# Moving small pieces of an attention pipeline: division ahead of the residual, two uses of a PSUM bank behind the scores, and the statistics of one group a group earlier

## What was changed

VectorE divides before it adds the residual. On TensorE the second turning of the output (step 2) and the second keys (step 5) go behind the scores of their steps; on ScalarE the copy of the position scores goes ahead of the copies of these two. The statistics of the second group of rows are taken one group earlier, in tiles of their own (`mv1`, `rs1`).

```diff
@@ VectorE, round_
-                            if earlier and b == 0:
-                                residual(g - 1, 1 - s, 0)
                             if more_2 and b in (1, 2):
                                 norm_h(g + 2, s, b - 1)
-                            if earlier and b == 4:
-                                residual(g - 1, 1 - s, 1)
                             if more_2 and b in (6, 7):
                                 norm_y(g + 2, b - 6)
                             if b:
                                 divide(g, b - 1)
                             elif earlier:
                                 divide(g - 1, GB - 1)
+                            if earlier and b in (0, 4):
+                                residual(g - 1, 1 - s, b // 4)
...
+                                if b == 6:
+                                    moments_again(1)
                             if isinstance(g, int) and g == NG - 1:
-                                if b == 2:
-                                    moments_again(1)
-                                if b == 5:
+                                if b == 1:
                                     second_norm(1)
@@ TensorE, round_
-                            if earlier and b == 2:
-                                turn_o(g - 1, 1)
...
-                            if more and b == 5:
-                                keys(g + 1, 1)
...
                                 content_alone(later(g, s, b + 2), g * (2 * PAIR * GB) + (2 * PAIR * (GB - AHEAD) + PAIR * (b + 1 - (GB - AHEAD)) + AT_START))
+                            if earlier and b == 2:
+                                turn_o(g - 1, 1)
+                            if more and b == 5:
+                                keys(g + 1, 1)
                             weighted(g, s, b)
@@ ScalarE, round_
                             exponentials(g, b)
...
+                            if b in (2, 5) and (b + AHEAD < GB or more):
+                                copy_f(*later(g, s, b + AHEAD))
                             if earlier and b == 2:
                                 copy_o(g - 1, 1)
...
-                            if b + AHEAD < GB or more:
+                            if b not in (2, 5) and (b + AHEAD < GB or more):
                                 copy_f(*later(g, s, b + AHEAD))
@@ DMA queue, round_: the second group of rows and its factors earlier
+                                if b == 7:
+                                    rows_again(1)        # group NG - 3, was NG - 2, b == 6
...
-                                if b == 7:
+                                if b == 5:
                                     put_factors(1)       # group NG - 1
@@ GpSimd, round_
-                            if isinstance(g, int) and g == NG - 2 and b in (3, 5):
+                            if isinstance(g, int) and g == NG - 2 and b in (3, 5, 7):
                                 powers_again((b - 3) // 2)
-                            if isinstance(g, int) and g == NG - 1 and b in (4, 6):
-                                powers_again(2 + (b - 4) // 2)
+                            if isinstance(g, int) and g == NG - 1 and b == 3:
+                                powers_again(3)
```

More of the change, by code:

```diff
@@ L574, in build @@
         mv3 = sb("mv3", [128, GB, 2])
+        mv1 = sb("mv3b", [128, GB, 2])
+        rs1 = sb("rs3b", [128, 2, GB])
         pw3 = sb("pw3", [128, 2, GB])
@@ L761, in put_factors @@
                         sp.wait_ge(s_po3, 2 * k + 2)
-                        sp.dma_start(c_dram[k % 2, :, :], rs3[:, 1, :]).then_inc(s_cp, 16)
+                        sp.dma_start(c_dram[k, :, :], (rs3, rs1)[k][:, 1, :]).then_inc(s_cp, 16)
                     def get_factors(k):
@@ L807, in round_ @@
                                     expert_folded(b - 3)
-                                if b == 6:
-                                    rows_again(1)
                             if b + AHEAD < GB or before(g, NG - 1):
@@ L872, in powers_again @@
                         pool.wait_ge(s_pi3, i + 1)
-                        if i == 3:
-                            pool.wait_ge(s_cp, 16)
-                        pool.tensor_tensor(rs3[:, i % 2, :], pw3[:, i % 2, :], mhalf[:, :], ALU.pow).then_inc(s_po3, 1)
+                        pool.tensor_tensor((rs3, rs1)[i // 2][:, i % 2, :], pw3[:, i % 2, :], mhalf[:, :], ALU.pow).then_inc(s_po3, 1)
                     powers(0, 0)
@@ L1353, in moments_again @@
                         v.wait_ge(s_hn[k], 16)
+                        found = (mv3, mv1)[k]
                         for b in range(GB):
@@ L1358, in moments_again @@
                         for b in range(GB):
-                            last = v.bn_aggr(mv3[:, b, :], st3[:, b, :])
+                            last = v.bn_aggr(found[:, b, :], st3[:, b, :])
                         link_again(last)
-                        v.tensor_scalar(pw3[:, 0, :], mv3[:, :, 1], 1e-5, None, ALU.add).then_inc(s_pi3, 1)
+                        if k:
+                            v.wait_ge(s_po3, 2 * k)
+                        v.tensor_scalar(pw3[:, 0, :], found[:, :, 1], 1e-5, None, ALU.add).then_inc(s_pi3, 1)
                     def second_norm(k):
                         v.wait_ge(s_po3, 2 * k + 1)
-                        link_again(v.tensor_tensor(rr3[:, 0, :], mv3[:, :, 1], rs3[:, 0, :], ALU.mult))
-                        link_again(v.tensor_tensor(rr3[:, 1, :], rr3[:, 0, :], rs3[:, 0, :], ALU.mult))
+                        found, first = (mv3, mv1)[k], (rs3, rs1)[k]
+                        link_again(v.tensor_tensor(rr3[:, 0, :], found[:, :, 1], first[:, 0, :], ALU.mult))
+                        link_again(v.tensor_tensor(rr3[:, 1, :], rr3[:, 0, :], first[:, 0, :], ALU.mult))
                         v.tensor_scalar(pw3[:, 1, :], rr3[:, 1, :], 1e-5, None, ALU.add).then_inc(s_pi3, 1)
@@ L1663, in moments, with first_norm @@
                         v.tensor_scalar(pw3[:, 1, :], rr3[:, 1, :], 1e-5, None, ALU.add).then_inc(s_pi3, 1)
-                    def first_norm(k, s):
+                    def first_norm(k, s, found, first):
                         v.wait_ge(s_tp, k)
                         for b in range(GB):
-                            last = v.tensor_scalar(XF[:, b, :], Hn[s][:, b, :], mv3[:, b, 0:1], rs3[:, 0, b:b + 1], ALU.subtract, ALU.mult)
+                            last = v.tensor_scalar(XF[:, b, :], Hn[s][:, b, :], found[:, b, 0:1], first[:, 0, b:b + 1], ALU.subtract, ALU.mult)
                         last.then_inc(s_nf, 1)
@@ L1690, in _ @@
                     attended(0, 0)
-                    first_norm(1, 1)
+                    first_norm(1, 1, mv1, rs1)
                     pre = 2 * NORM_STEPS
@@ L1704, in step @@
                         if not last_two:
-                            first_norm(k + 2, s)
+                            first_norm(k + 2, s, mv3, rs3)
                         if more:
```

## The computation

```python
h = alignment_gradient(x, y)                      # 128 x 128 x 128
# attention on layer_norm(h), 8 heads of 16
ac = jnp.einsum('bhqd,bhkd->bhqk', q + u, k)      # content
bd = rel_shift(jnp.einsum('bhqd,khd->bhqk', q + v, p))   # position
attn = jax.nn.softmax((ac + bd) / jnp.sqrt(16.), axis=-1)
out = jnp.einsum('bhqk,bhkd->bqhd', attn, v)
h = h + out @ W_out.T + b_out
h = h + feed_forward(layer_norm(h))               # its own layer norm, twice in all
```

## Where the time went without the edit

| | |
|---|---|
| median of 3 runs | 1440.14 us (1439.57 to 1442.39) |
| profiled execution, its time | 1438.92 us |
| profiled execution, its span | 1437.1 us |
| busy in the span: TensorE, VectorE, ScalarE, GpSimd | 77%, 74%, 51%, 33% |
| score additions of the attention (first and last maximum) | 495.8 to 1130.1 us |
| one group of 8 steps (from one projection of a second half, at 800.58 us, to the next, at 840.80 us) | 40.2 us |

### One profiled run, no edit

How to read it: one execution, slowest core, us unless ns; L and a number is a source line. 1 busy time by engine, 2 the same in 40 slices (tenths; PEclk the granted TensorE clock), 3 DMA queues, 4 the chain that set the end, 5 groups by cost and what they waited for, 6 DMA issues and landing times. The chain is left out here.

```text
span 1437.1 us, 22913 instructions
## 1 busy us (share of the span) xinstructions
PE 1110.3 (77%) x7819; PEld 629.9 (44%) x7819; DVE 1069.9 (74%) x2550; ACT 738.9 (51%) x1104; POOL 468.8 (33%) x303
## 2 busy tenths in 40 slices
PE   5687788700003789889888889888989799999998
PEld 2333333300002355555555555556656444444443
DVE  4899999989996477787787787788787555555541
ACT  5434233300001577777777777777876244444443
POOL 0000000000002366666766666666665311111110
PEclk9999899955555699999999999999999899999999
DMA  4211211024434478898888888898889444444431
GB/s 126 60 59 81 95 59 59 0 88 175 168 126 135 138 229 233 253 266 256 239 256 254 243 245 243 248 267 251 248 263 277 148 132 148 147 150 146 149 122 52
DMA packets 215714, 245.64 MB, mean 171 GB/s; under 512 B 15566, under 2 KB 197326, under 8 KB 214094
## 3 DMA queue, kind: packets, MB, share of 16 engines
q1 hardware_dynamic: 215629, 244.48, 54.9%
HBM read 134.75 MB, written 105.50 MB: 167 GB/s over the span
## 5 line engine op out<-in xcount | busy, mean ns | idle before, releaser
L863 POOL TENSOR_TENSOR S_all<-S_all,mx 128x1024 f32<-128x1024 f32 x128 | 242.7, 1896 | 235.3 <-DVE mx L1329 235.3
L1325 DVE TENSOR_TENSOR S_all<-bank,BD 128x1024 f32<-128x1024 f32 x128 | 156.3, 1221 | 58.0 <-PE bank L973 54.4
L973 PE MATMUL bank<-KTm,QU 32*128 32x256 f32 x1024 | 181.6, 427 | 22.8 <-PE bank L973 20.8
L1183 ACT ACTIVATE FS<-bank 128x1024 f32<-128x1024 f32 x128 | 145.4, 1136 | 98.5 <-PE bank L973 97.0
L973 PE MATMUL bank<-Pm,QV 32*128 32x256 f32 x1024 | 184.7, 434 | 4.7 <-DVE S_all L1325 2.4
L1329 DVE TENSOR_REDUCE mx<-S_all 128x8 f32<-128x1024 f32 x128 | 156.2, 1220 | 4.4
L1632 ACT ACTIVATE HG<-bank,c 128x512 f32<-128x512 f32 x128 | 87.7, 686 | 124.3 <-PE bank L1571 121.1
L835 POOL MEMSET mhalf<- 128x8 f32 x1 | 0.1, 104 | 444.3 <-POOLq L190 444.3
L1189 ACT ACTIVATE PT<-bank 128x1024 f32<-128x1024 f32 x128 | 131.0, 1024 | 27.0 <-PE bank L1025 23.4
L1025 PE MATMUL bank<-ident,S_all 128*128 128x128 f32 x1024 | 138.0, 278 | 4.7 <-POOL S_all L863 4.6
L1025 PEld LDWEIGHTS bank<-ident,S_all 128*128 128x128 f32 x1024 | 115.3, 142 | 42.4 <-issue 41.7
(11 more groups left out here) (201 smaller groups left out, 2308.1 us busy)
## 6 DMA issues: line engine op xcount, KB each, us to landing
f_dram<-FS SPq DMA_DIRECT2D x128, 516.0 KB, 4.4
BD<-f_dram SPq DMA_DIRECT2D x128, 512.0 KB, 5.6
Hr<-h_dram SPq DMA_DIRECT2D x32, 512.0 KB, 5.7
kk_dram<-KK SPq DMA_DIRECT2D x6, 2056.0 KB, 6.3
KK<-kk_dram SPq DMA_DIRECT2D x6, 2056.0 KB, 9.2
h_dram<-late SPq DMA_DIRECT2D x16, 512.0 KB, 3.6
Hx<-h_dram SPq DMA_DIRECT2D x16, 512.0 KB, 6.1
h_dram<-Hr SPq DMA_DIRECT2D x16, 512.0 KB, 6.8
```

Source lines behind the costliest of these rows:

```text
L863: pool.tensor_tensor(S[b % 4][:, :, :], S[b % 4][:, :, :], mx[:, b % 4, :].unsqueeze(2).to_broadcast([128, HEADS, N]), ALU.subtract).then_ ...
L973: return pe.matmul(bank[:, 2 * r * N:2 * (r + 1) * N], left[rows, :], right[rows, :, :], start=True, stop=True)
L1183: act.activation(FS[b % 4][:, :, 1:N + 1, :].rearrange("p a c z -> p a z c"), psum[0][:, :].rearrange("p (a z c) -> p a z c", a=HEADS // 2 ...
L1325: v.tensor_tensor(S[b % 4][:, :, :].rearrange("p (a z) k -> p a z k", z=2), psum[1][:, :].rearrange("p (a z k) -> p a z k", a=HEADS // 2, ...
```

## Measured

Run time went down by 0.59%.

| | before | after |
|---|---|---|
| median (lowest to highest) of 6 runs, us | 1439.86 (1438.57 to 1442.39) | 1431.97 (1426.95 to 1434.98) |
| ratio, 95% interval | | 0.9941 (0.9927 to 0.9955) |
| span of the profiled execution, us | 1437.1 | 1428.8 |
| first to last maximum of the attention, us | 634.3 | 624.6 |
| period of a group of 8 steps, us | 40.23 | 39.67 |

The change makes the kernel 0.6% faster, 7.9 us by the medians. The period is the distance between the first maxima of successive groups, read from the starts of that instruction and averaged over nine groups. It separates variants better than the whole time, whose runs spread by 4 to 8 us: single distances repeat to 0.1 us, and with only the statistics moved, which leaves these groups as they were, the mean came out 0.04 us off (40.27 us).

A forecast was written before the change was run, and what follows sets the result against it. The prediction took TensorE to set the pace of the attention. From 1440.1 us it took 7.5 us over 15 groups and 2.5 us in the last group, giving 1430 us, range 1419 to 1439.

The forecast's parts named there:

- 2.5 us at the end: Last group of the attention: TensorE's waits for divided sums and added scores shrink, moved statistics cost part again; gain 2.5 us.
- TensorE sets the pace of a group: Attention: a group of 8 steps takes 40.2 us, and TensorE's matmuls in it wait for little.
- At most 1.3 us a group: TensorE's waits for divided sums, turned output and second keys: at most 9.9 us go per 7.5 groups, 1.3 a group.
- VectorE is filled up to the score addition of step 5: Step 4: that addition starts at 805.76 us behind a scaling of 1.87 us; dividing first doesn't bring it forward.
- The copied sums of step 2 come 0.7 us later on ScalarE: Step 2: the position-score copy now stands ahead, delaying the sums' copy and TensorE's turning in step 3 by some 0.7 us.
- 0.5 us a group: Gain left per group after deductions, put at 0.3 to 0.7 us and taken as 0.5: 7.5 us over 15 groups.
- The way to the other side: ScalarE in step 2: later copied sums cost 0.9 us a group, loss 0.4 to 0.5 us a group, time 1447 us.

## Looking back

### Why the prediction was right, and where it was not

It forecast 1430 us by a gain of 7.5 us in the regular groups and 2.5 us at the end of the attention; the kernel took 1431.97 us, within the range of 1419 to 1439, and the trace shows 6.9 and 2.8 us. The time and the size of both gains were right; the reason given for the steady gain was wrong in part, and its size came out by luck.

The main cause of the measured gain is the move of the turned output behind the scores of step 2. Alone, it brought the period from 40.23 to 39.71 us and the kernel to 1434.05 us (ratio 0.9959, interval 0.9945 to 0.9972). It takes a transposition of 0.60 us and a wait of 0.35 us out of TensorE's way to these scores. VectorE could use only its own idle time before the addition of these scores, 0.57 and 0.48 us in two successive groups, since it was busy until then with statistics and a division; the period lost 0.52 us. The scores of step 2 feed a chain through VectorE and GpSimd that ends in step 7, where TensorE waits for divided sums; TensorE's work from there to the next scores of step 2 closes the loop. That this loop sets the period is shown by shortening GpSimd's power in it by 1.44 us, to a product that scales these rows by another number: in one run the period fell by 1.13 us, to 39.10 us, though TensorE never waits directly for the power. (ScalarE's copy of the position scores was moved together with the turned output and was not tried alone.)

Point by point:

- TensorE sets the pace of a group. Only from step 7 to the scores of step 2; in between it is the chain through VectorE and GpSimd, as the shortened power shows.
- "At most 1.3 us a group", by adding the waits of TensorE that the change aims at, the largest being that for divided sums in step 4. This step failed as a way to say what each piece is worth. With the division alone ahead of the residual the kernel took 1440.09 us (ratio 1.0005, interval 0.9992 to 1.0019) at a period of 40.24 us: the wait of 0.79 us in step 4 fell to 0.19 us and came back in step 6 as 0.47 and 0.23 us. With the turned output moved alone the same wait was gone, the division standing where it was. The second keys weren't tried alone; with them and the division the period was 39.67 us, with neither 39.71 us, so that the two together are worth at most some 0.04 us, which such traces can hardly tell from nothing.
- VectorE is filled up to the score addition of step 5, so that dividing first brings nothing forward there. Right, and more decisive than the prediction had it: in the traces this addition is a link of the loop.
- The copied sums of step 2 come 0.7 us later on ScalarE, and TensorE with them. The wait did grow, from 0.38 to 1.00 us. But it was counted against the gain, and no cost of it shows: when half of the normalising was taken from in front of that copy, the wait fell to 0.26 us, a wait of 0.61 us for VectorE appeared in step 5, and the period stayed at 39.68 us.
- 0.5 us a group. Measured 0.56 us (40.23 to 39.67). The estimate was near by luck, as two errors met: too much was expected of the division and the keys, and the rest was taken off for the wrong reason.
- 2.5 us at the end. Measured 2.8 us: group 14 longer by 2.2 us, the last shorter by 5.0 us. With the statistics moved alone it was 3.4 us (39.1 + 34.7 us before, 40.7 + 29.7 us there), and the kernel took 1436.52 us (ratio 0.9986, interval 0.9973 to 0.9999). Part of that is a stall that the prediction didn't see: the last instruction of the statistics, on 8 columns, took 1.62 us beside GpSimd's bias addition, and 0.17 us a group earlier. With the turned output alone the last two groups became 2.2 us longer together (39.5 and 36.4 against 39.1 and 34.7 us), for a cause that was not isolated.
- The way to the other side, a loss from ScalarE's order in step 2, didn't occur: the wait it builds on is off the loop, as moving half of the normalising showed.

The sum of the parts, by medians, is 5.5 us for the output, 3.1 us for the statistics and 0.5 us lost for the division: 8.1 us, against 7.9 us for the whole. The 0.5 us are within that run's interval around nothing, so the agreement is no closer than a few us.

### What to carry to other kernels

In a pipeline that several engines run in a fixed order, the waits of the busiest engine are not a list of gains: one that is removed returns at the next place where the same loop holds that engine. Follow the loop through one whole period, from an instruction back to itself in the next group, and change what lies on it; an instruction of an engine that is busy a third of the span, and that the busiest engine never waits for directly, can be worth more than any of those waits. The mean distance between two like instructions in successive groups shows a change of 0.1 us where the whole time spreads by several.

The Trainium skill (Perfetto Trace Analysis, section "Identifying the Most-Contended Engine") calls the engine with the highest occupancy the most contended, judges TensorE's headroom by other measures, and says to optimise that engine first. Here GpSimd is the least busy engine of the span (33%), and of the changes tried its power gave most, 1.13 us a group. Under "Optimization Strategy" the same page says to find what blocks each gap of the chosen engine and to make that start sooner or complete faster. Here making the division start sooner cut a gap of 0.79 us and left the period at 40.24 us; the power lies several engines further back on the same chain.

### What the runs showed of the hardware

Some instructions of VectorE are held while GpSimd is at work. Twice in each group VectorE scales four tiles with the same instruction; in the kernel before it took 1.11 us for four in step 3, behind the power, and 1.87 us in step 4 beside GpSimd's subtraction of 128x1024 elements:

```profile
803.09 1.90 POOL L863 TENSOR_TENSOR S_all<-S_all,mx 128x1024 f32<-128x1024 f32 x1 [3.71 <-DVE mx L1329]
...
803.96 1.87 DVE L1310 TENSOR_SCALAR Y<-Hx,mv,rs 128x128 f32<-128x128 f32 x4
```

The subtraction ends at 804.99 us; three of the four scalings at a quarter of 1.11 us each behind that come to 805.82 us, and the four end at 805.83. In the trace of the changed kernel the first of the four, taken by itself, took 1.10 us there, up to 803.44 us, and the subtraction ended at 803.37 (801.47 + 1.90):

```profile
802.34 1.10 DVE L1312 TENSOR_SCALAR Y<-Hx,mv,rs 128x128 f32<-128x128 f32 x1
```

So the first is held until GpSimd is done, and these 0.76 us (1.87 - 1.11) stand right before an addition of the loop in every group. The instruction on 8 columns at the end of the attention, 1.62 against 0.17 us, is held in the same way. Not every instruction is: the residual addition, 128x512 with one operand in PSUM, took 0.69 us in the kernel before both at 822.59 us, beside a subtraction from 822.55 to 824.45 us, and at 1139.06 us, with GpSimd idle. The Trainium skill (SBUF — State Buffer, section "🔬 SBUF: two separate sides") says that VectorE and GpSimd share a pair of ports as "an exclusive lock, not a bandwidth split": whichever starts first, GpSimd's instruction or one of VectorE that runs in a 2-port performance mode or has two inputs in SBUF (the latter only against one of GpSimd that reads SBUF), holds it for the whole instruction. The ends of the held instructions agree with it: 0.07 us behind GpSimd's for the scaling, 0.03 us for the instruction on 8 columns.
